# Streaming only the nonzero columns of a relative-position key table, with the pieces of four engines put in new places

## The edit

It has two parts. The first is in `scores`: the correction of tile i streams the columns from 8i - 19, or from 64u if that is further left, up to 8i + 27, instead of the fixed window.

```diff
-                        at = u * KB - NEAR
-                        lo, hi = max(0, at), min(S, at + WIN)
+                        at, first = u * KB - NEAR, i * QI
+                        lo, hi = max(0, min(u * KB, first - REL + 1)), min(S, first + QI + REL - 1)
```

The second part replaces the numbers of the order. `ENGINE_AT` has new numbers for PE, ACT and DVE and a few for POOL, and `MOVED` now has corrections for each engine by itself and for every sequence, where before the sequences 0, 6 and 7 had corrections and all engines had the same ones:

```diff
-    placed = [(t * PERIOD + at[k] + (MOVED[t][k] if t in MOVED else 0), k, t) for k in range(len(ALL)) for t in range(B)]
+    at, moved = ENGINE_AT[engine], MOVED[engine]
+    placed = [(t * PERIOD + at[k] + moved.get(t, {}).get(k, 0), k, t) for k in range(len(ALL)) for t in range(B)]
```

More of the change, by code:

```diff
@@ L84 @@
 PREPARE = once("norm0", "scale0", "turn0", "project0", "split0") + [("blocks", 0), ("blocks", 1)]
-PREPARE_AT = [-352, -331, -274, -259, -93, 0, 12]
 ATTENTION = (counted("scores", QUADS) + counted("turn", HALVES) + counted("relative", HALVES) + counted("keep_rv", RTC // 4)
@@ L90 @@
              + once("turn_out", "project_out"))
-ATTENTION_AT = [0, 60, 120, 180, 240, 300, 360, 420, 29, 74, 103, 142, 175, 185, 206, 225, 272, 278, 336, 379, 399, 416, 434,
-                446, 122, 128, 180, 191, 209, 219, 245, 245, 313, 315, 396, 408, 424, 440, 457, 463, 191, 289, 416, 467, 55,
-                24, 471, 491, 525, 550, 535, 551, 572, 585]
 FEED = (once("norm1", "root1", "scale1", "turn1", "down", "up")
@@ L100 @@
         + once("turn_mix", "out1", "root2", "scale2", "turn2", "gate", "gate_norm") + counted("experts", NP))
-FEED_AT = [585, 592, 602, 611, 626, 643, 652, 662, 664, 670, 673, 673, 673, 684, 699, 704, 707, 713, 718, 740, 741, 743,
-           759, 774, 781, 813, 816, 840, 855, 882, 907, 910, 920, 946, 958, 963]
 SECOND = (once("norm3", "scale3", "turn3", "qkv3", "sum3")
@@ L105 @@
           + once("back3", "divide3", "turn_o3", "out3", "norm4", "scale4", "turn4"))
-SECOND_AT = [974, 1031, 1059, 1088, 1112, 1141, 1156, 1173, 1175, 1177, 1192, 1220, 1221, 1227, 1236, 1257, 1268, 1274,
-             1303, 1358]
 LATE = once("route", "rank") + counted("chunk", NCH + 2) + once("turn_rw") + counted("join", 1 + NP) + once("store")
-LATE_AT = [1360, 1366, 1378, 1392, 1408, 1427, 1436, 1442, 1475, 1527, 1555, 1579, 1597, 1630, 1638, 1657, 1659, 1660,
-           1675, 1701, 1733, 1760, 1800, 1812]
@@ L111 @@
-LISTS = ("PREPARE", "ATTENTION", "FEED", "SECOND", "LATE")
 ALL = PREPARE + ATTENTION + FEED + SECOND + LATE
-ALL_AT = PREPARE_AT + ATTENTION_AT + FEED_AT + SECOND_AT + LATE_AT
-ENGINE_AT = {"PE": [-445.5, -339, -278, -249.5, -90, 113, 163, 0, 60, 120, 177.5, 241, 302.5, 360, 420, 38.5, 77, 96, 144.5,
[7 rows of a table removed]
-             "ACT": [-392.5, -327, -289, -256, -75.5, 57, 229, 0, 60, 120, 177.5, 245, 301.5, 360, 420, 32, 59.5, 101, 150.5, 165,
[7 rows of a table removed]
-             "DVE": [-354.5, -314, -290.5, -188, -88, 87, 141, 0, 60, 120, 178.5, 240, 301.5, 357.5, 420, 43, 65, 90, 131.5, 143,
[7 rows of a table removed]
-             "POOL": [-315.5, -292, -217.5, -205, -147.5, -27, 38, 0, 60, 120, 178.5, 245, 301.5, 360, 420, 12, 64, 91, 168.5, 181,
[7 rows of a table removed]
@@ L146 @@
-MOVED = {0: [-488, -493, -365, -195, -212, -252, -189, 0, 0, 0, 0, 0, 0, 0, 0, 9, -11, 5, 12, 10, 10.5, 10, 6, -1, 7, 5,
[18 rows of a table removed]
-PIECES = sorted([(at, k, piece) for k, (piece, at) in enumerate(zip(ALL, ALL_AT))])
-def in_turn(at):
-    placed = [(t * PERIOD + at[k] + (MOVED[t][k] if t in MOVED else 0), k, t) for k in range(len(ALL)) for t in range(B)]
+ENGINE_AT = {
[8 rows of a table added]
+    "ACT": [-392.5, -327, -654, -451, -75.5, 57, 229, 0, 60, 120, 187.5, 245, 301.5, 360, 420, 32, 59.8, 106, 150.5, 168, 187.4, 217,
[7 rows of a table added]
+    "DVE": [-343.2, -807, -290.5, -188, -300, 87, 141, 0, 60, 143.1, 182.3, 240, 282, 351.9, 420, 43, 65, 90, 131.5, 143, 166, 203,
[7 rows of a table added]
+    "POOL": [-315.5, -292, -217.5, -205, -147.5, -27, 38, 0, 60, 120, 178.5, 245, 301.5, 360, 420, 12, 64, 91, 168.5, 181, 193, 215,
[7 rows of a table added]
@@ new lines, with in_turn @@
+MOVED = {
[69 rows of a table added]
+    "ACT": {0: {0: -488, 1: -493, 4: -212, 5: -252, 6: -189, 9: 21.3, 15: 9, 16: -11.3, 18: -9.3, 23: 14.6, 25: 5, 27: 14, 28: 15, 29: -6,
[58 rows of a table added]
+    "DVE": {0: {0: -499.3, 2: -365, 3: -195, 5: -252, 6: -189, 8: 32.8, 10: -3.8, 12: 19.5, 13: 22.9, 15: 9, 16: -11, 17: 5, 18: 12, 19:
[56 rows of a table added]
+    "POOL": {0: {0: -488, 1: -493, 2: -365, 3: -195, 4: -212, 5: -252, 6: -98.9, 15: 9, 16: -11, 17: 5, 18: 12, 19: 10, 20: 10.5, 21: 10,
[37 rows of a table added]
+def in_turn(engine):
+    at, moved = ENGINE_AT[engine], MOVED[engine]
+    placed = [(t * PERIOD + at[k] + moved.get(t, {}).get(k, 0), k, t) for k in range(len(ALL)) for t in range(B)]
@@ L170, in in_turn @@
     return [(t, ALL[k]) for _, k, t in sorted(placed)]
-TURNS = {engine: in_turn(at) for engine, at in ENGINE_AT.items()}
-assert len(ALL_AT) == len(ALL)
+TURNS = {engine: in_turn(engine) for engine in ENGINE_AT}
+assert all(len(at) == len(ALL) for at in ENGINE_AT.values())
 W_COLS = [("ident", P), ("head_mask", H0), ("query_mask", QI), ("head_mask3", H1), ("earlier", NE * NE), ("half", P),
```

## The program it belongs to

```python
idx = jnp.clip(pos[None, :] - pos[:, None], -MAX_REL, MAX_REL) + MAX_REL      # MAX_REL = 20
rk2, rv2 = rel_k[idx], rel_v[idx]
attn = softmax((einsum('bhqd,bhkd->bhqk', q, k) + einsum('bhqd,qkd->bhqk', q, rk2)) / scale)
w1 + w2 = einsum('bhqk,bhkd->bhqd', attn, v) + einsum('bhqk,qkd->bhqd', attn, rv2)
```

## Baseline

| | |
|---|---|
| median of 3 runs | 733.3 us (732.82 to 733.8) |
| span of the profiled execution | 736.6 us |
| busy: PE, DVE, ACT, POOL | 646.7, 548.8, 381.3, 146.1 us |
| share of the span | 88%, 75%, 52%, 20% |
| granted PE clock, mean | 0.958 of 2.4 GHz |
| first scores of sequence 1, 2, 3, 7 | 64.3, 138.2, 208.9, 528.4 us |

### One profiled run, no edit

One profiled execution on the slowest core, in us unless ns is written; L12 is line 12 of the kernel. 1 busy time (PEld: TensorE's weight loads), 2 busy tenths in 40 slices (PEclk: granted clock), 3 DMA queues, 4 the chain that ended last, 5 costly groups with the idle time before them and its releaser, 6 DMA issues.

```text
span 736.6 us, 16761 instructions
## 1 busy us (share of the span) xinstructions
PE 646.7 (88%) x6432; PEld 517.3 (70%) x6432; DVE 548.8 (75%) x1337; ACT 381.3 (52%) x907; POOL 146.1 (20%) x178
## 2 busy tenths in 40 slices
PE   2698577987999999999999999899999998789987
PEld 1576355765787688778876788678876886467666
DVE  2432596679868986899689976898779966977375
ACT  3375245456655654674566565575466454413532
POOL 2413201330233023300521051302330012010100
PEclk9799589999999999999999999999999999887999
DMA  5502000200110002000210011000200010000000
GB/s 132 227 2 24 14 1 9 23 9 1 15 16 10 1 16 22 11 1 1 27 21 1 1 24 16 9 1 9 30 2 1 2 15 9 1 8 0 2 8 7
DMA packets 75908, 13.43 MB, mean 18 GB/s; under 512 B 69803, under 2 KB 74933, under 8 KB 75701
## 3 DMA queue, kind: packets, MB, share of 16 engines
q1 hardware_dynamic: 73202, 10.78, 8.1%
q0 software_dynamic: 384, 1.05, 0.5%
q10 hardware_dynamic: 2244, 0.55, 0.3%
HBM read 8.95 MB, written 3.16 MB: 16 GB/s over the span
## 4 chain that ended last, share of the span: by engine, by line
PE 41%; DVE 28%; issue 18%; ACT 6%; POOL 3%; DMA 2%; SPq 1%; POOLq 0%; ACTq 0%; DVEq 0%
PE bank L1147 5%; DVE prod L883 5%; DVE lg L889 4%; PE bank L1168 4%; PE bank L1354 4%; PE bank L1270 4%; PE bank L1355 3%; DVE prod L908 3%; PE bank L1210 3%; DVE at L914 3%; DVE nmx L832 3%; ACT pm L547 3%; PE bank L1186 3%; PE bank L1157 2%; DVE xo L1062 1%
## 5 line engine op out<-in xcount | busy, mean ns | idle before, releaser
L547 ACT ACTIVATE pm<-bank,nmx 128x256 f32<-128x256 f32 x256 | 100.3, 480 | 58.7 <-DVE nmx L832 58.5
L832 DVE TENSOR_REDUCE nmx<-bank 128x2 f32<-128x512 f32 x128 | 82.1, 683 | 44.5 <-PE bank L1157 44.4
L555 ACT ACTIVATE pT<-bank 128x512 f32<-128x512 f32 x128 | 76.5, 598 | 65.0 <-PE bank L1168 64.0
L1147 PE MATMUL bank<-kT,qbd 64*64 64x256 f32 x1024 | 87.7, 405 | 10.4 <-POOL qr L657 9.3
L1168 PE MATMUL bank<-w,pm 128*128 128x128 f32 x512 | 81.9, 284 | 16.2 <-ACT pT L555 10.0
L612 ACT ACTIVATE ha<-bank,w 128x256 f32<-128x256 f32 x104 | 49.6, 477 | 67.5 <-PE bank L1355 67.5
L1168 PEld LDWEIGHTS bank<-w,pm 128*128 128x128 f32 x512 | 59.8, 145 | 29.8 <-ACT pm L547 15.9
L1186 PE MATMUL bank<-tv,pT 128*128 128x128 f32 (+1 forms) x512 | 79.7, 278 | 0.2 <-ACT pT L555 0.2
L1042 DVE SCALAR_TENSOR_TENSOR hu<-bank,w,ha 128x256 f32<-128x256 f32 x104 | 49.9, 480 | 36.5 <-ACT ha L612 35.7
L1186 PEld LDWEIGHTS bank<-tv,pT 128*128 128x128 f32 x512 | 70.0, 195 | 6.0 <-issue 4.4
L1354 PE MATMUL bank<-xfT,w 128*128 128x256 f32 x208 | 67.7, 408 | 3.7 <-DVE hu L1042 3.5
(11 more groups left out here) (203 smaller groups left out, 1294.1 us busy)
## 6 DMA issues: line engine op xcount, KB each, us to landing
w<-wpack_dram SPq DMA_DIRECT2D x1, 3944.0 KB, 11.9
xin<-x_in_dram SPq DMA_DIRECT2D x8, 128.0 KB, 2.1
d_qdh<-qdh SPq DMA_DIRECT2D x8, 128.0 KB, 1.8
d_rv<-rvs SPq DMA_DIRECT2D x64, 16.0 KB, 2.2
out_dram<-xo POOLq DMA_DIRECT2D x8, 128.0 KB, 2.3
qc<-d_qdh SPq DMA_DIRECT2D x15, 64.0 KB, 3.7
tv<-d_ev SPq DMA_DIRECT2D x1, 736.0 KB, 4.5
w<-wpack_dram SPq DMA_DIRECT2D x1, 513.0 KB, 5.2
```

What stands on the lines that cost most here:

```text
L547: a = act.activation(pm[:, s % 2, c, j], b_s[c][:, j * S:(j + 1) * S], exp, bias=nmx[:, i:i + 1])
L555: act.activation(view(pT, (c * RTC + 2 * s) * C * P, [[1, 2 * C * P]]), b_t[:], copy).then_inc(pT_ready[0], 1)
L832: v.tensor_reduce(nmx[:, i:i + 2], b_s[c][:].rearrange("p (j k) -> p j k", j=2), AX_X, ALU.max, negate=True).then_inc(max_ready[0], 1)
L1147: mm(b_s[c][cols:cols + P // 2, j * S:(j + 1) * S], qbd[rows:rows + P // 2, i], kT[rows:rows + P // 2, t % 2, u], start=True, stop=False, ...
```

## On the chip

New time over old: 0.985, so faster.

The changed kernel takes 723.4 us (median of 4 runs, 722.15 to 729.18) against 733.55 for the kernel before (4 runs, 732.82 to 737.08). The ratio is 0.985, 95% interval 0.980 to 0.990, so 7 to 15 us less. The forecast was 710 with a gain of 23.6 us: the direction was right and the time lies in the range, but the gain is less than half of what was forecast.

What follows compares the result with a forecast made beforehand. PE's own work was taken to set the middle's pace, with idle PE in the start. Columns 11.6, order 0 in the middle, 10 in the start, 2 in the end: 23.6 us, so 710 us, range 697 to 726.

Steps and rivals of the forecast that it cites:

- The quads: Each quad, two rounds of eight instructions per line in the scores: narrower windows save 0.21 us, 13.2 us for 64 quads.
- The floor: In the quads' narrow passes: no pass counted under 64 columns, 56 ns, as its weights must load.
- The 32 quads of the middle count in full, 6.6 us: Four periods from 209 to 528.4 us: PE sets the pace, so narrower windows save 4 x 1.65 us.
- The middle is upset: Rival, four middle periods: DVE loses more to late PE pieces than its free time; slower, 741 us; chance 0.06.
- I count 10: Start, 64 to 209 us: the new order fills idle PE, about 12 us staying, some already counted under columns.
- The way of `qr`: Start, sequence 2: `qr` passes DVE, memory and POOL by about 117 us, barely in time for 2.scores0.
- the 4 us that were counted for the columns in the start: Start's 24 quads: narrower windows worth 5.0 us, mostly on the way of their sequence, so 4 counted.
- I count 2: End, 25.1 us of idle PE: the new order gains 2 us, bounds a loss of 3 and gain of 7.
- 1 for the columns: End, sequence 7's 8 quads: narrower windows worth 1.7 us, only 1 counted because PE is idle there.
- The premise of part two: Whole kernel, new order: no instruction is added, so only waits can change; 0 counted in the middle.
- the forecast's own of 701 to 719: Whole time: range from bounds of 7 to 15 us for the columns and 4 to 16 for the start.
- the two rivals in which one of the gains fails: Narrow passes cost what wide ones do, 721 us, chance 0.12; the start's waits only move, 722 us, chance 0.16.

Runs made afterwards that it cites:

- e8: The changed kernel with every window of fewer than 64 columns widened to 64: 725.8 us, 0.985 of the kernel before.
- e12: The changed kernel with every window cut to 8 columns, leaving out most of the correction: 725.7 us, 0.983 of the kernel before.
- e13: The kernel before, wide windows and old order, with one wait: POOL's masked queries wait for DVE's scaling of `hh` of the sequence behind; 735.2 us, ratio 1.000.
- e9: The kernel before with narrow windows, old order, and one wait of POOL's masked queries for DVE's scaling of `hh`: 726.8 us, ratio 0.984.
- e6: The kernel before, wide windows and old order, with three POOL waits changed to keep it apart from DVE's scalings of `hh`: 734.0 us, ratio 0.997.
- e5: The kernel before with narrow windows, old order, and three POOL waits changed to keep it apart from DVE's scalings of `hh`: 726.3 us, ratio 0.987.
- e2: The kernel before with the new order alone, keeping the wide windows: 731.1 us, ratio 0.992.
- e1: The kernel before with the narrow windows alone, keeping the old order: 740.6 us, ratio 1.007.
- e14: The kernel before with narrow windows, new order up to sequence 3's first scores, old behind, and POOL's masked queries waiting for `hh`: 715.6 us, ratio 0.976.
- e7: The changed kernel with two POOL waits changed, those of the bias add and the residual add: 725.1 us, 0.986 of the kernel before.
- e3: The kernel before with narrow windows and the new order only up to the first scores of sequence 3, old order behind: 725.3 us, ratio 0.984.
- e11: The changed kernel with three POOL waits changed, for bias add, residual add and masked queries: 723.7 us, 0.979 of the kernel before.
- e4: The kernel before, unchanged, run and profiled again: 735.3 us, ratio 0.999.

## Review

### Why the prediction was wrong

**The quads: right.** 0.206 us forecast, 0.19 to 0.197 measured. The floor was mis-sized (56 ns, measured 43), with little in it. The rule of the Trainium skill (TensorE: Matmul & The Clock Gate, "LDWEIGHTS (loading the stationary operand)"), columns over 1.2 in ns, made an estimate of 53 ns for the load of 64 columns; e8 and e12 agree that there is a floor and show it lower, at 43.

**"The 32 quads of the middle count in full, 6.6 us": wrong, the first of two failures.** The columns gave 3.7 us there with one wait of POOL (e13 to e9), 4.0 with three (e6 to e5), 4.7 in the new order (e2 to after), and cost 4.4 in the old order as it stood (before to e1). The first two pairs have no low clock in the middle. In e2 it falls once, in its second period, and 2.3 of the 4.7 us are of that period; in e1 it falls three times. PE at 96% had been read as PE setting the pace alone. It waits briefly some five times a period for things that ACT and DVE finish at their own time, and when its own work shortens, it waits longer there. In the first period of e13 its wait for `rwT` is 0.8 us, in that of e9 it is 1.1:

```profile
PE bank L1382 <- ACT rwT L499: 0.8, 1, 0.8
```

```profile
PE bank L1382 <- ACT rwT L499: 1.1, 1, 1.1
```

That is 0.3 of the 0.7 us that this period loses of the quads' 1.6. In the other three periods L1382 waits for `xo` alone. Over the whole middle, e13 and then e9:

```profile
PE bank L1382 <- DVE xo L1063: 2.0, 4, 0.7
```

```profile
PE bank L1382 <- DVE xo L1063: 2.5, 4, 1.0
```

With `rwT` that makes 2.8 and 3.6 us, while PE's idle time grows from 10.0 to 11.6. The rest is in smaller steps and was not taken apart, and no experiment moved `rwT` or `xo` itself: the size of the loss is shown, its cause is read from the trace and not tested.

**"The middle is upset", given 0.06: it happened, in e1.** The mechanism was not the one named. Not late pieces of PE, but DVE's scalings held up by POOL. The trace of before had it in plain sight: of the scalings of `hh` by L792 in the middle, every second one took 1060 ns and the others 340. It was not read. The period from 4 to 5 of e1, 81.4 us, holds both its parts: 0.9 us of wait and, after PE's longer idle time, 3.4 us of the low clock, 1.5 us by comparison with the period ahead of it. SBUF — State Buffer, section "SBUF: two separate sides" of the Trainium skill, says that VectorE in some of its modes and GpSimd share a pair of ports, which the first to begin holds for its whole instruction. The traces agree with the holding: in all profiles here, a scaling of `hh` held up by one POOL operation ends 79 to 89 ns after it. They do not agree on who is first, going by the recorded starts: with a lead of 18 to 55 ns over POOL the scaling was still the one held (8 times), and from 57 ns on it ran freely.

**The start, "I count 10": 2.scores0 was forecast at 118 us and came at 117.2, 3.scores0 at 195 and came at 196.7.** The way of `qr` was in time: from 100 us to 3.scores0, L1342 never waits for it. Against the profile of before this is 12.2 us. But by e2 the order alone moves 3.scores0 from 209 to 202.0, so 7 us, and in the old order the columns move it hardly at all (210.5 in e1, 207.5 in e5, 208.6 in e9, against 208.2 to 209.4 with wide windows). So the second failure has two mis-sized terms: the order brings about 7 us where 10 were counted, and the 4 us that were counted for the columns in the start are not there on their own. In the new order the two together reach 195.8 to 202.6, a range that holds e2's 202.0 with wide windows.

Much of this range goes with the low clock: from 1.scores0 to 3.scores0, the narrow windows in the new order take 132.6 us with 7 us of low clock (e14), 135.7 and 137.3 with 14 (after, e7) and 137.6 and 140.2 with 24 (e3, e11). Wide ones take 136.2 with 14 (e2), so there the columns give nothing that shows; what they give lies ahead of 1.scores0, which comes at 62.8 to 63.2 us instead of 63.5 to 64.7 in the old order. At 24 us of low clock the old order takes 143.5 and 145.9 (e6, e13), so the order is worth about 6 us behind 1.scores0. That the mark came within 2 us of the forecast is in part luck: three kernels with the same start (e3, after and, but for one wait, e14) reach it at 199.6, 196.7 and 195.8.

**The end, "I count 2" for the order and 1 for the columns: nothing.** 207.9 after 208.2. With the new order the end takes 206.4 to 210.8 us in all six kernels that have it, with the old order and narrow windows 202.5 to 208.6. Low clock moves it by several us (202.5 with 8 us of it in e9, 208.2 with 21 in before), so only this much is shown: the new order gains nothing there.

**Together.** Forecast 11.6 for the columns and 12 for the order. Measured by ratios: 5.7 for the order (e2), and 5.3 more for the columns on top of it (0.985 over 0.992), 10.9 in all. The premise of part two, that with no instruction added only waits can change, did not hold: DVE's own instructions took 9.0 us more in the middle. Both terms are about half of their forecast, for the reasons above; each is known to some 3 us only, by the intervals. The range of 697 to 726 held, the forecast's own of 701 to 719 did not. The range was that wide because of the two rivals in which one of the gains fails, at 721 and 722. Neither happened: narrow passes cost less, and the waits of the start did not just move. So that the time came out beside them is luck.

**What stays open.** Why executions of one kernel differ by 10 us: only profiled ones show where the low clock falls. And what the second collision costs, that of POOL with `on` and `hb` in the new order. In e2, e8 and e11 the low clock of the middle begins within 0.7 us after PE's waits for these two, as it does in e1 after the wait for `hh`; in the changed kernel, e7 and e12 it does not fall there. And e13's middle gained 2.8 us that its whole time, by the ratio, does not show.

### What to carry to other kernels

A saving on an engine that is 96% busy need not be worth its own size (here 3.7 us of the 6.3 that the quads save): count the short waits in a period, each can grow, and test the saving alone before it is credited. Before work is made shorter, list the DVE operations with two typical durations (here 340 and 1060 ns) and what POOL runs beside them; one wait that sends POOL behind them turned a loss of 0.7% into a gain of 1.6% (e1 to e9, 740.6 to 726.8 us). And take more than one profile where runs of one kernel spread by 10 us, before a difference of 5 is explained.

### What the runs showed of the hardware

- A DVE scaling of a 128x128 tile from SBUF takes 270 to 350 ns alone, and up to 1176 beside POOL operations of 1040 to 1070 ns (once in a run's end, behind several of them, over 1600). Held up, it ends 79 to 89 ns after the POOL operation. With a lead of up to 55 ns by the recorded starts it was held up, in e1, e3, e7, e8 and after. With 57 ns or more (e3, before, e4) it took 337 to 344 ns and POOL's operation 1163 to 1183 instead of 1040.
- A pass of a 64x64 quarter product with its own weights, in a round of eight up to the next round, does not get shorter below about 50 columns: 43 ns with 8, 27 and 46 columns, 57 with 64. A whole quad still falls from 1.240 to 1.208 us between 27 to 46 columns and 8.
- In e1, PE was idle 1.1 to 1.4 us more in a period than before, with one wait of 1.5 us for `hh` instead of one of 0.6. Straight after that wait came a 3.4 us stretch at 1.2 GHz in three periods of four, and the first period had the same wait and kept its clock. Before and e9 had no low clock in over 300 us of the middle. In e2, e8 and e11 one such stretch follows two waits of 0.9 to 1.2 us within 3 us; the changed kernel has the same two and kept its clock.
- Executions of one kernel on one chip: 730.8 us at a mean granted clock of 0.980, 741.7 at 0.955.
